# Gate rows spread by K-stacked fp32r products amid other work, layer norms in halves, opening loads in pieces, head weights ahead of the tables

**Trace summary.** The page is one execution under the profiler, slowest core; times in us unless marked ns, Lnnn a source line. Parts: engine busy times, 40 slices in busy tenths (PEclk is TensorE's granted clock), DMA queues, the critical chain, the costliest instruction groups (busy, mean ns, idle before and its releaser), DMA issues.

```text
span 1564.9 us, 23363 instructions
## 1 busy us (share of the span) xinstructions
PE 1428.9 (91%) x8492; PEld 1152.3 (74%) x8492; DVE 1046.9 (67%) x1510; ACT 633.1 (40%) x1295; POOL 701.9 (45%) x468
## 2 busy tenths in 40 slices
PE   6787789999997999979999999999898988989998
PEld 3555447875884778768999999999776776746886
DVE  4628445664864888857777777777546999933654
ACT  2322242333332332346666666666324545432000
POOL 2233326763872767542144214400363665623664
PEclk9899889997998999989999999999999999987999
DMA  3101112331323322100000000000131212211232
GB/s 126 47 27 55 55 34 68 94 88 34 94 75 119 95 87 91 51 23 23 15 9 22 22 2 21 32 18 1 42 104 42 82 55 67 75 34 54 94 94 68
DMA packets 31034, 87.69 MB, mean 56 GB/s; under 512 B 3424, under 2 KB 3552, under 8 KB 30560
## 3 DMA queue, kind: packets, MB, share of 16 engines
q1 hardware_dynamic: 30944, 86.53, 17.5%
HBM read 85.46 MB, written 1.05 MB: 55 GB/s over the span
## 4 chain that ended last, share of the span: by engine, by line
PE 66%; DVE 18%; ACT 9%; issue 7%; DMA 1%; DVEq 0%; ACTq 0%; SPq 0%
PE psum L770 19%; PE psum L771 18%; PE psum L772 18%; DVE conv_acc L2326 4%; DVE part_max L2210 3%; PE psum L1187 3%; ACT expo L1649 2%; PE psum L997 2%; ACT expo_t L1656 2%; ACT expo L1644 2%; PE psum L803 2%; PE psum L799 1%; DVE expo_t L1847 1%; DVE sq_sum L2439 1%; DVE xn L1847 1%
## 5 line engine op out<-in xcount | busy, mean ns | idle before, releaser
L605 POOL TENSOR_SCALAR wpair<-landing 128x1024 fp32r<-128x1024 f32 (+3 forms) x120 | 114.5, 954 | 462.3 <-PE psum L772 336.8
L608 POOL TENSOR_TENSOR wpair<-landing,wpair 128x1024 fp32r<-128x1024 f32 (+3 forms) x120 | 255.2, 2127 | 10.0
L770 PE MATMUL psum<-xn,wpair 128*128 128x512 f32 x508 | 213.0, 419 | 23.3 <-DVE xn L1847 19.4
L772 PE MATMUL psum<-xn,wpair 128*128 128x512 f32 x508 | 208.5, 410 | 0.0
L771 PE MATMUL psum<-xn,wpair 128*128 128x512 f32 x508 | 208.3, 410 | 0.0
L1847 DVE TENSOR_TENSOR expo_t<-psum,expo_t 128x512 fp32r<-128x512 f32 (+1 forms) x224 | 143.6, 651 | 76.8 <-ACT expo_t L1656 74.8
L1656 ACT CAST expo_t<-psum 128x512 fp32r<-128x512 f32 (+1 forms) x224 | 124.1, 563 | 119.5 <-PE psum L1187 118.6
L770 PEld LDWEIGHTS psum<-xn,wpair 128*128 128x128 f32 x508 | 100.5, 198 | 57.7 <-issue 18.5
L770 PE MATMUL psum<-expo_t,kv_pair 128*128 128x256 f32 (+1 forms) x416 | 133.6, 321 | 4.1 <-DVE expo_t L1847 4.1
L1187 PE MATMUL psum<-const,expo 128*128 128x128 f32 (+1 forms) x832 | 127.9, 273 | 5.0 <-DVE kv_t L1847 4.4
L2210 DVE TENSOR_REDUCE part_max<-psum 128x1 f32<-128x804 f32 x128 | 122.7, 987 | 10.0 <-PE psum L772 8.2
(11 more groups left out here) (299 smaller groups left out, 3418.3 us busy)
## 6 DMA issues: line engine op xcount, KB each, us to landing
landing<-in_weights SPq DMA_DIRECT2D x71, 512.0 KB, 3.5
landing<-in_weights SPq DMA_DIRECT2D x97, 256.0 KB, 2.6
kv<-in_ctx SPq DMA_DIRECT2D x8, 832.0 KB, 4.4
landing<-in_weights SPq DMA_DIRECT2D x16, 384.0 KB, 3.0
landing<-in_weights SPq DMA_DIRECT2D x15, 320.0 KB, 2.9
rope_k<-in_rope_k SPq DMA_DIRECT2D x1, 1664.0 KB, 6.5
const<-in_constants SPq DMA_DIRECT2D x1, 1184.0 KB, 7.4
x<-in_x SPq DMA_DIRECT2D x1, 1024.0 KB, 4.9
```

The costliest lines, as they stand in the source:

```text
L605: pool.tensor_scalar(wpair[:, slot, 0, 0:width], landing[:, slot, 0:width], 1.0, 1.0, ALU.mult, ALU.mult).then_inc(chunk_high, 1)
L608: pool.tensor_tensor(wpair[:, slot, 1, 0:width], landing[:, slot, 0:width], wpair[:, slot, 0, 0:width].bitcast(F32), ALU.subtract).then_in ...
L770: pe.matmul(out, w(0), act(0), start=start, stop=False)
L772: return pe.matmul(out, w(1), act(0), start=False, stop=stop)
```

**Timings so far.**

| what | value |
|---|---|
| time before, median of 3 runs | 1566.93 us (1565.11 to 1569.76) |
| profiled execution | 1566.68 us, span 1564.9 us |
| TensorE (PE) busy | 1428.9 us, 91% of the span |
| VectorE (DVE) busy | 1046.9 us, 67% |
| ScalarE (ACT) busy | 633.1 us, 40% |
| GpSimd (POOL) busy | 701.9 us, 45% |
| chain of waits, share of the span | PE 66%, DVE 18%, ACT 9%, issue 7%, DMA 1% |

**Computes.**

```python
x = x + _L0_xattn_ref(_layernorm(x), ctx_512, ...)   # stage A
x = x + _L0_attn_ref(_layernorm(x), ...)             # stage B
x = x + _L0_ffn_ref(_layernorm(x), ...)              # stage C
x = x + _L1_xattn_ref(_layernorm(x), ctx_512, ...)   # stage D
x = x + _L1_attn_ref(_layernorm(x), ...)             # stage E
x = x + _L1_ffn_ref(_layernorm(x), ...)              # stage F
...
# C, for each of two passes j: six gated experts and two shared ones
gate = xt @ Wg[j] + bg[j]
_, ids = jax.lax.top_k(gate, K)
in_top = jax.nn.one_hot(ids, NE, dtype=gate.dtype).sum(-2) > 0
w = jax.nn.softmax(jnp.where(in_top, gate, -jnp.inf), axis=-1)
h = jnp.einsum('th,nhe->nte', xt, Wup) + bup[:, None, :]
h = jax.nn.silu(jnp.einsum('nte,nef->ntf', h, Wsw) + bsw[:, None, :]) * h
eo = jnp.einsum('nte,neh->nth', h, Wdn) + bdn[:, None, :]
out = jnp.einsum('nth,tn->th', eo, w[:, :N])
...
# F: eight experts, the two best of a token, each with a low-rank part
w = vals / jnp.clip(vals.sum(axis=-1, keepdims=True), 1e-09)
We = jnp.sum(jax.nn.one_hot(idx, E, dtype=w.dtype) * w[..., None], axis=1)
mid = jax.nn.silu(xf @ Wg[e]) * (xf @ Wu[e])
oe = mid @ Wd[e] + xf @ A[e] @ B[e] * LORA_SCALE
out = out + We[:, e:e + 1] * oe
```

**Change tried.**

- The gate weights are split into a high and a low part that stand stacked on the contraction rows (rows 0 to 7 and 32 to 39, and the high part again in 64 to 71), so that one fp32r product with a stacked selecting matrix spreads a row, and one with the stacked split bias gives the bias term. The spreads stand between products of other experts; expert 2's up products (C) and expert 1's first and second products (F) come ahead of them, and `hid` has two buffers.
- A layer norm works on two halves of the tokens: the chain of the second half runs behind that of the first, and the first products of the stage go by halves. The sums of the first tiles of `x` stand inside the last products of the stage before (two tiles in B, C and D, one in E and F).
- `x` is loaded in four tiles, the averaging matrix is set by VectorE, and constants and small weights are loaded behind the first two chunks of weights.
- In D the first chunks of head weights are loaded ahead of the rope table and the context, and GpSimd waits for the table later. In E one convolution step stands ahead of a wait.

The diff, cut to its core:

```diff
...
+    def both_halves(a):
+        stacked = np.zeros((32 + NE, a.shape[1]), np.float32)
+        stacked[0:NE] = stacked[32:32 + NE] = a
+        return stacked
+
+    put("select", both_halves(np.repeat(np.eye(NE, dtype=np.float32), P, axis=1)))
+    put("select_lora", both_halves(np.where(i[None, :] // LORA == e[:, None], 2.0, 0.0).astype(np.float32)))
...
+    down_bias = np.zeros((W_ROWS, H), np.float32)
+    for row in (0, 32, 64):
+        down_bias[row:row + NE] = np.concatenate([i["L0_ffn_bdn"], i["L0_ffn_bsd"][None], np.zeros((1, H), np.float32)])
+    put("c_down_bias", down_bias)
...
+            w_rows = sb("w_rows", [W_ROWS, T], F32R, scope)
+            w_split = sb("w_split", [P, G, W_ROWS], F32R, scope)
+            bias_r = sb("bias_r", [W_ROWS, H], F32R, scope)
+            select_r = sb("select_r", [32 + NE, NE * P], F32R, scope)
+            select_lora_r = sb("select_lora_r", [32 + NE, P], F32R, scope)
+            hid = sb("hid", [P, 2, 2, T], F32, scope)
...
-            sp.dma_start(x[:, :, :], x_in).then_inc(inputs_in, 16)
-            sp.dma_start(const[:, :], constants_in).then_inc(smalls_in, 16)
-            sp.dma_start(small[:, :], small_in).then_inc(smalls_in, 16)
+            for f in range(FT):
+                sp.dma_start(x[:, f, :], x_in[:, f, :]).then_inc(tile_in[f], 16)
...
-                if region[1] == starts["D1"]:
-
+                if region[1] == starts["D1"] + 2:
+
+                    stage, n0, at0, widths, reps = region
+                    run_region(sp, (stage, n0, at0, widths, 1), load)
                     sp.wait_ge(x_ready, 4 * 3)
                     sp.dma_start(rope_k[:, :, :, :], rope_k_in.rearrange("a p k d -> p a k d")).then_inc(tables_in, 16)
                     sp.dma_start(kv[:, :, :], ctx_in[0]).then_inc(ctx_loaded, 16)
+                    region = (stage, n0 + len(widths), at0 + P * sum(widths), widths, reps - 1)
...
+                if region[0] == "A":
+                    _, n0, at0, widths, _ = region
+                    for j, w in enumerate(widths):
+                        if j == 2:
+                            sp.dma_start(const[:, :], constants_in).then_inc(smalls_in, 16)
+                            sp.dma_start(small[:, :], small_in).then_inc(smalls_in, 16)
+                        load(n0 + j, (n0 + j) // 2, at0 + P * sum(widths[:j]), (n0 + j) % 2, w)
...
-                if n0 == starts["D1"]:
-                    pool.wait_ge(tables_in, 16)
...
+                        if part == 0:
+                            pool.wait_ge(tables_in, 16)
...
+            def means(k, tiles):
+
+                for f in tiles:
+                    pe.wait_ge(x_ready, 4 * (k - 1) + f + 1) if k else pe.wait_ge(tile_in[f], 16)
+                    mm = pe.matmul(bank(LN_BANKS[k][0]), mean_w[:, :], x[:, f, :], start=f == 0, stop=f == FT - 1)
+                if f == FT - 1:
+                    mm.then_inc(ln_mean, 1)
+
+            def square_sums(k, half, pair):
+
+                pe.wait_ge(ln_squared, 4 * k + 2 * half + pair + 1)
+                for f in (2 * pair, 2 * pair + 1):
+                    mm = pe.matmul(bank(LN_BANKS[k][1 + half])[:, 0:T // 2], mean_w[:, :], sq[:, f, HALVES[half]],
+                                   start=f == 0, stop=f == FT - 1)
+                if pair:
+                    mm.then_inc(ln_var, 1)
+
+            def layer_norm(k, first, meanwhile=None):
+
                 if not k:
-                    pe.wait_ge(inputs_in, 32)
-                    pe.wait_ge(smalls_in, 32)
-                for f in range(FT):
-                    if k:
-                        pe.wait_ge(x_ready, 4 * (k - 1) + f + 1)
-                    mm = pe.matmul(bank(mean_bank), constant("mean"), x[:, f, :], start=f == 0, stop=f == FT - 1)
-                mm.then_inc(ln_mean, 1)
-                for f in range(FT):
-                    pe.wait_ge(ln_squared, 4 * k + f + 1)
-                    mm = pe.matmul(bank(var_bank), constant("mean"), sq[:, f, :], start=f == 0, stop=f == FT - 1)
-                mm.then_inc(ln_var, 1)
+                    pe.wait_ge(mean_set, 1)
+                means(k, range(first, FT))
+                for half in range(2):
+                    for pair in range(2):
+                        square_sums(k, half, pair)
                 if meanwhile is not None:
                     meanwhile()
 
-            def wide(slot, first_tile, act, out, kts=FT, close=True, norm=None):
+            def normal_ready(k, half, f):
+                pe.wait_ge(ln_low, 8 * k + 4 * half + f + 1)
+
+            def half_tokens(half, f):
+
+                return lambda part: xn[:, part, f, HALVES[half]]
+
+            def normal_tiles(k, tiles):
+
+                for half in range(2):
+                    for f in range(FT):
+                        normal_ready(k, half, f)
+                        for out, weights_of, signal in tiles:
+                            mm = product(out[:, HALVES[half]], weights_of(f), half_tokens(half, f),
+                                         start=f == 0, stop=f == FT - 1)
+                            if half and f == FT - 1:
+                                mm.then_inc(signal, 1)
+
+            def slot_tile(slot, first_tile):
...
-            def out_projection(n0, tiles):
+            def out_projection(n0, tiles, norm):
 
                 for m in range(FT):
+                    if m == FT - 1:
+                        means(norm, (0, 1))
...
+            layer_norm(0, 0, context_products)
             pe.wait_ge(v_in, 4)
-            project(1, 1, 0, norm=0)
+            chunk_ready(1)
+            normal_tiles(0, [(bank(0), slot_tile(1, 0), chunk_used)])
...
-                    mm = pe.transpose(bank(5)[0:NE, g * P:(g + 1) * P], gate_s[:, 5, g, :], constant("ident"))
+                    mm = pe.transpose(bank(5)[0:W_ROWS, g * P:(g + 1) * P], w_split[:, g, :].bitcast(F32),
+                                      constant("ident"))
                 mm.then_inc(rows_turned, 1)
-                pe.wait_ge(rows_in, p + 1)
-
-            def spread_rows(p, first_spread, experts):
-
-                for e in range(experts):
-                    if e >= 2:
-                        pe.wait_ge(spread_in, first_spread + e - 1)
-                    pe.matmul(bank(5 + e % 2), constant("select", NE)[:, e * P:(e + 1) * P], w_rows[:, :],
-                              start=True, stop=True).then_inc(spread, 1)
-                pe.wait_ge(spread_in, first_spread + experts)
-
-            def two_tiles(n, slot, act, first_bank, signal, kts=FT, norm=None):
+
+            def spread_row(e, k_bank):
+
+                pe.matmul(bank(k_bank), select_r[:, e * P:(e + 1) * P], w_rows[0:32 + NE, :], start=True, stop=True
+                          ).then_inc(spread, 1)
+
...
-                layer_norm(2)
+                layer_norm(2, 2)
             for p in range(2 if runs("C") else 0):
-                up_tiles(p, 0)
-                gate_products(p)
+                if p:
+                    up_tiles(p, 0)
+                    gate_products(p)
+                else:
+                    n = up_chunk(0, 0, 0)
+                    pe.wait_ge(setup, 10)
+                    chunk_ready(n)
+                    chunk_ready(n + 1)
+                    normal_tiles(2, [(bank(0), lambda f: quarter_tile(n, f), chunk_used),
+                                     (bank(1), lambda f: quarter_tile(n + 1, f), chunk_used),
+                                     (bank(4)[0:NE, :], gate_tile(0), logits)])
                 second_products(p, 0)
                 turn_logits(p)
                 up_tiles(p, 1)
                 turn_rows(p)
-                spread_rows(p, SPREAD_0[p], GATED)
+                pe.wait_ge(hid_high, 2 * (NE * p + 1) + 1)
+                up_tile(p, 2, 0)
+                pe.wait_ge(rows_in, p + 1)
+                for e in range(4):
+                    spread_row(e, C_SPREAD_BANKS[e])
                 second_products(p, 1)
-                for m in range(FT):
-                    pe.matmul(bank(4 + m), small_at("c_down_bias", NE)[:, m * P:(m + 1) * P], w_rows[:, :],
-                              start=True, stop=False)
-                for e in range(1, NE):
-                    if e > 1:
-                        second_products(p, e)
+                for e in range(4, GATED):
+                    pe.wait_ge(spread_in, SPREAD_0[p] + e - 3)
+                    spread_row(e, C_SPREAD_BANKS[e])
+                up_tile(p, 2, 1)
+                for m in (0, 3, 1, 2):
+                    pe.wait_ge(spread_in, SPREAD_0[p] + (3, 5, 6, 4)[m])
+                    pe.matmul(bank(4 + m), bias_r[:, m * P:(m + 1) * P], w_rows[:, :], start=True, stop=False)
+                down_products(p, 0)
+                for e in range(2, NE):
+                    second_products(p, e)
                     if e < NE - 1:
                         up_tiles(p, e + 1)
                     down_products(p, e - 1)
```

(182 more changed lines are left out.)

252 lines of the change are left out of this document (142 added, 110 removed).

**After the run.** The edit saved 4.1% of the run time.

The changed kernel takes 1500.91 us (median of 4 runs, 1499.05 to 1504.73) against 1568.12 us for the kernel before on the same chip. The ratio is 0.9585, with a 95% interval of 0.9568 to 0.9603: faster by 4.2%. The profiled execution took 1504.73 us, its span is 1501.8 us.

The account below looks back on a forecast made before the run. TensorE was taken as the limit, in slow fp32 products or idle behind a serial chain. Gate rows 36, layer norms 22, opening some 4 and orders 2 us sum to 64 us, giving 1503 us, range 1488 to 1520.

Parts of the forecast that it names:

- Gate rows: Spreads and bias products in C's two passes and F: cheaper fp32r products save 13 us per pass, 10 us in F: 36 us.
- Layer norms: Five layer norms: two mean sums move into waiting time, half the square sums leave the way; about 4.5 us each, 22 us.
- Opening: First loads: TensorE waits until 10.49 us; with x alone in front it starts some 4 us sooner.
- Orders of loads and convolutions: Order of loads in D and of convolutions in E, counted together as 2 us.
- The way to a slower time: Fixed VectorE and ScalarE orders stall TensorE at gates and layer norms, later weight chunks slip: 1578 us; 0.03 for slower.

**Why the prediction was right.**

Forecast were 1503 us, 1488 to 1520; measured 1500.91 us. The main cause of the outcome is the gate rows: with their part of the change alone the kernel took 1529.34 us, 36.5 us less than the 1565.88 us of the kernel before beside it, more than half of the whole gain. It is neither the cheap products nor their place alone. In the changed kernel, fp32 products put back in the new places cost 23.2 us (1524.12 us), one block of all spreads with fp32r products 10.5 us (1511.44 us), and both 44.1 us (1545.02 us). In the profiles both together lengthen C by 31.1 us, nearly all of the 34.0 us that C gained by the gate rows alone. In F they account for 5.8 of 10.9 us; the rest was not taken apart.

**Gate rows, 36 us forecast: right in the sum, by a mechanism that was priced too low.** The step took the rows' 17.0 us in a pass of C and 13.29 us in F, and set against them the new products and some waits: 13 us for each pass and 10 us for F. C and F became shorter by 44.9 us with this part alone, 34.0 of it in C, 17 us a pass. The step misread the 17.0 us. They hold 4.4 us of expert 1's second products, which stay, and leave out about as much ahead of them, two waits and the first four spread instructions; that the two errors cancel is luck. What the sum left out beside that is the clock and the neighbours. TensorE in the first pass of C in the kernel before:

```profile
...
220.37 1.98 PE L997 MATMUL psum<-w_rows,const 8*128 8x512 f32 x4 [0.84 <-DVE w_rows L2037]
223.96 6.83 PE L997 MATMUL psum<-w_rows,const 8*128 8x512 f32 x8 [1.61 <-ACT wide_w L1537]
231.46 0.79 PE L770 MATMUL psum<-hid_pair,wpair 128*128 128x512 f32 x1 [0.67 <-ACT wide_w L1537]
...
232.90 0.63 PE L770 MATMUL psum<-hid_pair,wpair 128*128 128x512 f32 x1
...
235.87 5.10 PE L1079 MATMUL psum<-w_rows,small 8*128 8x512 f32 x8
240.90 0.80 PE L770 MATMUL psum<-xn,wpair 128*128 128x512 f32 x1
...
```

TensorE waited for the rows and for copies, its granted clock fell, and the slow products and those behind them ran at half speed: eight spread instructions took 6.83 us, and 3.70 us where fp32 products were put back amid other work; expert 1's second products took 4.4 us (231.46 to 235.87), and 3.0 us in the changed kernel. The windows of the two kernels from expert 1's up products to the end of the bias products in the first pass of C, which hold expert 2's up products as well after the change (stretch, its length, then busy us and instructions of PE, PEld, DVE, ACT and POOL, PE's granted clock, DMA share, GB/s), first before, then after:

```profile
...
213.00:241.00 28.00, 24.87 (x65) 12.91 (x65) 14.34 (x25) 11.10 (x18) 9.55 (x8) 0.76 0.13 38
...
```

```profile
...
204.00:223.00 19.00, 18.59 (x81) 13.82 (x81) 17.11 (x28) 12.11 (x21) 12.33 (x11) 1.00 0.25 69
...
```

The granted clock was 0.76 and is 1.00. With all spreads put back in one block, even fp32r products ran at the lower of the two levels, 1.2 GHz (granted clock 0.50), behind a wait of 2.71 us, and with fp32 products as well twelve instructions took 10.61 us. The Trainium skill, in "TensorE: Matmul & The Clock Gate", section "What's actually happening", says of this clock: "the default state is throttled, and activity releases the throttle"; the traces agree, with 0.76 around the waits and 1.00 where other products fill them. That D's loops became longer by 9.9 us in the run with the gate rows alone then brought the net back to about the 36 us that were forecast, by coincidence.

**Layer norms, 22 us forecast: too much.** Two parts of this step failed. "Two of four mean sums move ahead into time that waited for the last tile": there was no such time, except ahead of F, where TensorE waited 1.63 us for the last tile and one sum was moved. Elsewhere the first sum started right behind the last product of the stage before, and now the moved sums delay that product's result instead; at C, VectorE's wait for it grew from 2.11 to 3.81 us. From VectorE's timeline of the changed kernel, the third and fourth addition to `x`:

```profile
...
174.69 0.69 DVE L2027 TENSOR_TENSOR x<-x,psum 128x512 f32<-128x512 f32 x1 [2.11 <-PE psum L810]
179.19 0.69 DVE L2027 TENSOR_TENSOR x<-x,psum 128x512 f32<-128x512 f32 x1 [3.81 <-PE psum L810]
...
```

With the sums put back the kernel took 1502.82 us, which can't be told from the changed one. "Normal tiles then come about as fast as the products want them, so little is given back": in C and F most was given back. The first products of C start 3.6 us sooner after the projection, which two sums have made longer, and then TensorE stands 3.17 us for VectorE, which still has the second half and the split bias and selecting tables to write; in F it stands 3.00 us for split weights. The row of F in TensorE's timeline of the changed kernel:

```profile
...
1350.23 0.79 PE L808 MATMUL psum<-xn,wpair 128*128 128x512 f32 x1 [3.00 <-POOL wpair L638]
...
```

With the layer norms whole again and the sums at their head the kernel took 1520.19 us, 19.3 us more; but in the profiles 6.7 of 16.0 us of that are D's loops, which the edit doesn't touch. The part of the layer norms themselves is about 9 us against the profile of the changed kernel, in B, D and E, and 13 us against that of the kernel with the sums put back, which has 1.0 us in C and 2.2 us in F. Either is well short of 22 us.

**Opening, about 4 us forecast: right.** Between the run with the gate rows alone and the one with whole layer norms and all other parts, TensorE's first sums start 6.0 us sooner (4.51 instead of 10.55 us), and stage A went from 82.5 to 78.7 us. **Orders of loads and convolutions, 2 us forecast: probably too little.** The same two runs differ by 9.1 us in all, which leaves 5.3 us; their profiles show 3.4 us in D outside its loops and 1.5 us in E. Nothing was run with the orders alone, and the intervals are wide enough for 2 us. D's first head states come 17.0 us after the stage's start instead of 22.6 us, and a wait of 8.5 us for split weights ahead of them is gone, now that their weights are loaded ahead of the tables.

**What no step had:** a loss of 4.8 us in D's loops, told below. It and the layer norms' shortfall of 9 to 13 us were made up by the gate rows, which gave C and F 9 us more than forecast, and in part by the orders of loads. The number was right because errors of either sign cancelled: the main mechanism, slow products on TensorE's path, held, but that the sum came within 3 us is luck.

**The way to a slower time** was put at 1578 us, by stalls at each gate and each layer norm. Such stalls came (3.17 and 3.00 us), and took back a part of the layer norms' gain, not more than the removed products had cost.

**What to carry to other kernels.**

A wait in front of slow products costs more than the wait and the products: with the clock at its lower level they and their neighbours took about twice as long here, so price the products behind a gap too, and fill a gap before the products in it are made cheap or beside it. Ahead of moving work into a gap, look in the timeline whether the engine is idle there at all; if it is busy on both sides, moving gains nothing. A stage that starts sooner is only worth what its next wait lets through: look there for the next engine that isn't ready.

**What the runs showed of the hardware that was not expected.**

D's score and context loops took 431.6 us before and 436.4 us in the changed kernel, 441.5 us with the gate rows alone and 443.1 us with whole layer norms, though their code and data are the same. Each figure is one execution, and executions of one kernel differ by several us, but all seven traced kernels with the new gate rows lie above the kernel before, from 433.8 to 443.1 us. In the changed kernel TensorE stands twice in the loops, 3.6 us in all, for exponentials of ScalarE (line 1797), where the kernel before has only one of 1.3 us for another tile, and the products behind the first of them start 0.33 us apart, where it is 0.18 us at the upper clock:

```profile
...
748.86 0.70 PE L808 MATMUL psum<-kv_t,q_pair 128*128 128x402 f32 x1 [1.94 <-ACT expo L1797]
749.36 0.54 PE L809 MATMUL psum<-kv_t,q_pair 128*128 128x402 f32 x1
749.69 0.54 PE L810 MATMUL psum<-kv_t,q_pair 128*128 128x402 f32 x1
...
```

A part of the 4.8 us lies there; what made these waits isn't shown. From the DMA view within the loops (690 to 1110 us before, 637 to 1062 us after), the queue that carries instructions (packets, MB, share), before and then after:

```profile
...
q8 instruction: 12, 0.20, 0.2%
...
```

```profile
...
q8 instruction: 30, 0.49, 0.5%
...
```

It carries 30 packets where it carried 12; over the whole loops it is 13 before and 30 in each of the seven others. In the kernel with whole layer norms TensorE's timeline has a gap inside one product, between two matmuls that need nothing new, and the next ones run at the lower clock:

```profile
...
757.20 0.34 PE L809 MATMUL psum<-kv_t,q_pair 128*128 128x402 f32 x1
759.70 0.70 PE L810 MATMUL psum<-kv_t,q_pair 128*128 128x402 f32 x1 [2.16 <-issue]
760.20 0.54 PE L808 MATMUL psum<-kv_t,q_pair 128*128 128x402 f32 x1
...
```

Two such gaps make 4.3 us there; the changed kernel has none in its loops. The Trainium skill states, in "Runtime: NRT & Kernel Launch", section "Instruction fetch mechanics", that a taken branch to code outside the window that is held makes the engine wait for a load of instructions. The packets fit that, with loops that lie elsewhere in a program of another length, but no run shows it. Their number alone doesn't set the time: the two kernels with all spreads in one block carry 30 each, and their loops took 433.8 us with fp32r and 440.6 us with fp32 products. Nothing was run with the loops alone moved, so the cause stays open.
